# The end of the first attention: half of the outputs turned, projected and added between the last groups, the last weights by TensorE

## The chip, the cores and the metric

One core of one Trainium2 chip runs the whole program as one launch. The metric is device time in microseconds (us): the median over runs of the program's time on the chip. Beside it one execution was taken by the hardware profiler; all rows below are of that execution. PE is TensorE (PEld its weight loads), DVE is VectorE, ACT is ScalarE, POOL is GpSimd and SP is SyncE.

## The reference, cut to what matters

The program computes four pre-norm layers of 2 x 1024 tokens with 128 features, each an attention and a feed-forward part. The change is in the attention of the first layer, which has 16 heads of 8 features:

```python
x = x + _L0_attn_ref(_layernorm(x), w_attn, b_attn, w_proj, b_proj)
...
qkv = hidden_states @ w_attn + b_attn
q, k, v = jnp.split(qkv, 3, axis=-1)
...
mask = jnp.where(delta > 0, (-ALPHA * log_d).astype(dtype), 0)
mask = jnp.where(delta < 0, -jnp.inf, mask)
```

Here delta is the key's position minus the query's, and log_d the logarithm of delta + 1. A query sees itself and the keys after it, and the mask takes the logarithm of the distance off the scores, which is the same as multiplying each exponential by a weight 1/(distance + 1). Then come softmax, the product with v, the projection by w_proj with its bias, and the residual add. The feed-forward part of the layer begins with a layer norm of the result.

## The kernel before, in words

Tokens lie in 16 tiles of 128, in 4 chunks of 512 (`CH`); chunks 0 and 1 are the first sequence (1024 tokens), chunks 2 and 3 the second. `l0_attn` (from L173) works through 8 units (`UNITS`): one sequence and 4 heads each, units 0 to 3 for the first sequence, 4 to 7 for the second. A unit has 12 groups (`GROUPS`, `NG`): for the first 512 queries the key tiles 7 down to 0 (groups 0 to 7), for the second 512 the key tiles 7 down to 4 (groups 8 to 11). The columns of a group are the queries that see the key tile: 512, 384, 256 and 128 in groups 4 to 7 and again in groups 8 to 11. A group has two halves of two heads.

The steps of a half: `scores_by_key` (TensorE, L503) makes the scores of 128 keys against the queries; `exp` (ScalarE, L598) makes the exponentials. The weight by distance is applied in one of two ways, which `shares` (L287) chooses beforehand for each half by estimated costs: either GpSimd multiplies the exponentials (`weigh`, L423), and TensorE adds a causal mask to the scores where the tile lies on the diagonal (L515, two bf16 matmuls per half); or TensorE adds the weight's logarithm to the scores (L510 and L511, four matmuls per half from the rounded parts `log_high` and `log_low`). `BY_POOL` holds the halves that GpSimd weighs. In unit 7 these are both halves of groups 7, 8 and 11 and one half each of groups 5, 6, 9 and 10, among others.

After a group `times_v` (TensorE, L532) multiplies it with the values and adds up in bank 7 of PSUM. After groups 7 and 11 the sum is complete for 512 queries: ScalarE takes it (`take_num`, L606), TensorE turns it (`turn_num`, L541), and VectorE divides by the row sums (`divide`, L689 and L692) into `o`, which is the tile `xn` of the layer norm.

The order is one list, `schedule`, written out by due times; each engine runs through it and does its own steps in order. `times_v` of a group is due 7 halves after its first half (`LAG` 3), so the last scores (group 11 of unit 7) are followed on TensorE by `turn_num` of the first 512 queries, `times_v` of groups 8 to 11, and `turn_num` of the second 512. Four PSUM banks (3 to 6) go round among scores and turns; banks 0 to 2 serve the row maxima of the next unit and are not used any more at the end of unit 7.

Behind the list stands the end of the part. TensorE turns `o` for chunks 0 to 3 (L552), then projects each chunk by `wo` (L557); ScalarE copies each turned chunk into `oT` (L621), one buffer, so a copy waits for the projection before it; VectorE adds the projection to the residual x (L703). After each add `after(dve, c)` does the next norm's statistics of that chunk (L94, L98) and the normalisation of the chunk before (L106), which waits for the reciprocal root that GpSimd makes (L117, L119). The next part's first transposes on TensorE (L152) wait for the fourth add.

```python
        for c in range(NC):
            act.wait_ge(o_turned, c + 1)
            if c:
                act.wait_ge(y_mm, c)
            nc.scalar.activation(oT, m.ps[:, c, :], ACT.Copy).then_inc(oT_set, 1)
```

Of the kernel before, what the change touches and what calls it, by code (L numbers as in the profile page):

```python
# [17 lines left out]
P = 128  # L18
# [154 lines left out]
def l0_attn(nc, m, A, sem, sb, norm):  # L173
# [45 lines left out]
    oT = numT[:, 0, :]  # L219
# [68 lines left out]

    def shares():

        by_pool, pool, gone = set(), 0.0, 0.0
        for h in range(UNITS * HALVES):
            n = h // 2 % NG
            k = 2 * width(n)
            gone += 1.75 * k
            if pool + (1500 if diagonal(n) else 0) <= gone:
                by_pool.add(h)
                pool += 80 + 2.25 * k
        return by_pool  # L300
# [144 lines left out]
    def tensor(pe):  # L445
# [98 lines left out]
        do = {"max": scores_by_query, "turn_max": turn_maxima, "exp": scores_by_key, "times_v": times_v, "turn_num": turn_numerators}  # L544
        for what, u, n in schedule():
            if what in do:
                do[what](u, n)
        pe.wait_ge(max_set, 2 * NP * UNITS)
        for c in range(NC):
            pe.wait_ge(o_set, min(UNITS * QC, (c // QC + 1) * G * QC))  # L550
            for j in range(TPC):
                mm = nc.tensor.transpose(m.ps[:, c, j * P:(j + 1) * P], o[:, c * TPC + j, :], m.ident[:, :])  # L552
            mm.then_inc(o_turned, 1)
        for c in range(NC):
            pe.wait_ge(oT_set, c + 1)
            for j in range(TPC):
                mm = nc.tensor.matmul(m.ps[:, c, j * P:(j + 1) * P], oT[:, j * P:(j + 1) * P], wo[:, :], start=True, stop=True)  # L557
            mm.then_inc(y_mm, 1)

    def scalar(act):  # L560
# [52 lines left out]
        do = {"exp": exp, "take_num": take_numerators, "take_max": take_maxima}  # L613
        for what, u, n in schedule():
            if what in do:
                do[what](u, n)
        for c in range(NC):
            act.wait_ge(o_turned, c + 1)
            if c:
                act.wait_ge(y_mm, c)  # L620
            nc.scalar.activation(oT, m.ps[:, c, :], ACT.Copy).then_inc(oT_set, 1)  # L621

    def vector(dve, after):
# [71 lines left out]
        do = {"max": maximum, "split": split_maxima, "divide": divide}  # L695
        for what, u, n in schedule():
            if what in do:
                do[what](u, n)
        for c in range(NC):
# [4 lines left out]
            after(dve, c)  # L704

# [1887 lines left out]
```

## Time and profile before

| what | value |
|---|---|
| median of 3 runs | 1112.68 us (1106.85 to 1120.25) |
| the profiled execution | 1102.42 us |
| its span (first to last instruction) | 1100.3 us |
| PE busy | 896.0 us (81%) |
| DVE busy | 665.8 us (61%) |
| POOL busy | 512.2 us (47%) |
| ACT busy | 427.8 us (39%) |

Busy times are of the whole span, over stages with different limits. In the timeline a row gives the start in us from the span's start, the length of a merged run of equal instructions, the engine, the line of the kernel, the operation, what it writes and reads, and their count; in brackets stands how long the engine was idle before and what ended it.
### The profile page before, as it was taken

Reading aid. Unit: us, or ns where it says so; the run is one execution under the profiler, and the core shown is the slowest. Engines: PE = TensorE matmul, PEld = TensorE weight load, DVE = VectorE, ACT = ScalarE, POOL = GpSimd, SP = SyncE. Lnnn points to the kernel's source line nnn. Section 1 sums busy time; section 2 is a strip of 40 time slices with the busy share of each in tenths; the row PEclk is TensorE's granted clock in tenths of the full one; section 3 lists DMA queues with packets and bytes.
Section 4 is the critical chain, followed back from the end, with each engine's and each line's share of the span. In section 5 each row is a group of like instructions: output and inputs, shape, how many; then the busy total and the mean of one; then the engine's idle time right before and its main releaser. Section 6 shows DMA issues by size and latency. Waiting matters only on the chain. (4 is left out here: it accounts for less than half of the span.)

```text
span 1100.3 us, 17965 instructions
## 1 busy us (share of the span) xinstructions
PE 896.0 (81%) x6334; PEld 606.8 (55%) x6334; DVE 665.8 (61%) x1876; ACT 427.8 (39%) x1024; POOL 512.2 (47%) x463
## 2 busy tenths in 40 slices
PE   4668999999999867267899699994998987389992
PEld 2122333333333356155566588994895756389982
DVE  6767778686872075879687656778003666533334
ACT  2323665565666441113111276774334211032220
POOL 5425888888898831053222344555200001156661
PEclk9657999899999988758799799997999998599997
DMA  4800110110000000001000000302000001266764
GB/s 146 257 1 1 31 31 2 30 30 19 13 2 24 1 22 8 0 15 40 1 2 1 10 21 10 134 9 77 1 1 1 1 10 30 89 188 216 217 196 145
DMA packets 38893, 55.95 MB, mean 51 GB/s; under 512 B 6954, under 2 KB 26290, under 8 KB 38678
## 3 DMA queue, kind: packets, MB, share of 16 engines
q1 hardware_dynamic: 36310, 49.70, 14.9%
q0 software_dynamic: 2496, 5.12, 1.6%
q8 instruction: 52, 0.85, 0.3%
q14 instruction: 35, 0.29, 0.1%
HBM read 43.66 MB, written 10.94 MB: 50 GB/s over the span
## 5 line engine op out<-in xcount | busy, mean ns | idle before, releaser
L423 POOL TENSOR_TENSOR arena<-arena 128x1024 f32<-128x1024 f32 (+3 forms) x105 | 201.0, 1946 | 42.4 <-ACT arena L598 42.3
L665 DVE CUSTOM_DVE_ANT_0 ps<-ps,arena 128x512 f32<-128x512 f32 (+3 forms) x256 | 148.7, 640 | 45.3 <-PE ps L480 44.4
L598 ACT ACTIVATE arena<-ps 128x512 f32<-128x512 f32 (+3 forms) x320 | 137.3, 491 | 89.4 <-PE ps L511 58.1
L480 PE MATMUL ps<-arena 48*128 48x512 bf16 (+3 forms) x384 | 103.9, 371 | 24.9 <-DVE arena L665 15.9
L117 POOL TENSOR_SCALAR vareps<-meanvar 128x4 f32<-128x4 f32 x32 | 7.9, 246 | 213.2 <-DVE meanvar L98 213.2
L503 PE MATMUL ps<-arena 51*128 51x512 bf16 (+3 forms) x384 | 76.0, 349 | 6.0 <-DMA arena<-arena 5.2
L2075 PE MATMUL ps<-arena 128*128 128x128 f32 x624 | 79.9, 284 | 0.0
L480 PEld LDWEIGHTS ps<-arena 48*128 48x128 bf16 x384 | 28.3, 95 | 91.3 <-DVE arena L665 55.1
L2075 PEld LDWEIGHTS ps<-arena 128*128 128x128 f32 x624 | 76.4, 200 | 0.0
L152 PE MATMUL ps<-ident,xn 128*128 128x128 f32 x128 | 26.0, 352 | 59.4 <-DVE x L921 19.9
L532 PE MATMUL ps<-arena 128*9 128x512 f32 (+3 forms) x640 | 67.7, 495 | 3.9 <-POOL arena L423 3.9
L661 DVE TENSOR_REDUCE arena<-ps 128x1 f32<-128x512 f32 (+3 forms) x128 | 55.8, 483 | 22.7 <-PE ps L480 22.1
L423 POOL TENSOR_TENSOR xnT<-xnT,arena 128x1024 f32<-128x1024 f32 (+1 forms) x28 | 52.6, 1898 | 30.1 <-ACT xnT L598 30.1
L1401 PEld LDWEIGHTS ps<-arena 128*128 128x128 f32 x512 | 62.1, 192 | 2.7
L2241 DVE TENSOR_TENSOR arena<-ps,arena 128x512 f32<-128x512 f32 x39 | 27.0, 691 | 60.5 <-PE ps L2075 59.7
L1401 PE MATMUL ps<-arena 128*128 128x128 f32 x512 | 62.3, 275 | 0.0
L503 PEld LDWEIGHTS ps<-arena 51*128 51x128 bf16 x384 | 20.6, 94 | 73.3 <-ACT arena L598 30.3
L165 ACT ACTIVATE xnT<-ps 128x512 f32<-128x512 f32 x32 | 18.7, 595 | 106.9 <-PE ps L152 99.9
L2035 POOL DMA_INDIRECT expert_rows<-arena x39 | 38.5, 988 | 45.0 <-ACT arena L2123 44.4
L2022 POOL DMA_INDIRECT arena<-token_rows,arena x39 | 37.9, 973 | 37.8 <-DVEq L2223 25.4
L152 PEld LDWEIGHTS ps<-ident,xn 128*128 128x128 f32 x128 | 19.6, 183 | 62.7 <-issue 43.0
L2109 ACT ACTIVATE arena<-ps 128x512 f32<-128x512 f32 x39 | 23.3, 597 | 74.3 <-PE ps L2075 74.3
(341 smaller groups left out, 2081.0 us busy)
## 6 DMA issues: line engine op xcount, KB each, us to landing
arena<-in_L_ffn_w SPq DMA_DIRECT2D x39, 512.0 KB, 3.7
arena<-scratch SPq DMA_DIRECT2D x32, 192.0 KB, 4.0
arena<-in_L_ffn_w SPq DMA_DIRECT2D x16, 256.0 KB, 3.4
scratch<-arena SPq DMA_DIRECT2D x12, 256.0 KB, 4.4
arena<-expert_rows SPq DMA_DIRECT2D x8, 256.0 KB, 4.9
scratch<-arena SPq DMA_DIRECT2D x4, 384.0 KB, 5.0
scratch<-arena SPq DMA_DIRECT2D x12, 128.0 KB, 4.3
x<-in_x SPq DMA_DIRECT2D x4, 256.0 KB, 3.9
```

The costliest lines, as they stand in the source:

```text
L152: last = nc.tensor.transpose(m.ps[:, self.banks[n % len(self.banks)], j * P:(j + 1) * P], m.xn[:, n * TPC + j, :], m.ident[:, :])
L423: nc.gpsimd.tensor_tensor(e, e, weight[:, at:at + k].unsqueeze(1).broadcast_to([P, 2, k]), ALU.mult).then_inc(weighed, 1)
L480: nc.tensor.matmul(m.ps[:, (2 * k + e) % MAX_BANKS, 0:wd], qs[rows, u % BUFS, pair, i * P:(i + 1) * P], ks[rows, u % BUFS, pair, first:fir ...
L503: mm = nc.tensor.matmul(m.ps[:, bank, 0:wd], ks[rows, u % BUFS, p, kt * P:(kt + 1) * P], qs[rows, u % BUFS, p, CH * qc:CH * qc + wd], star ...
L532: mm = nc.tensor.matmul(m.ps[PAD * h:PAD * h + HD + 1, 7, 0:wd], vones[:, b * TB + kt, u % G * GH + h, :], probs(u * NG + n)[:, h, 0:wd], ...
L598: nc.scalar.activation(probs(g)[:, 2 * p + e, 0:wd], m.ps[:, BANK[h, e], 0:wd], ACT.Exp, scale=SCALE).then_inc(exps, 1)
L661: nc.vector.tensor_reduce(negrest[:, h, i:i + 1], scores, AX.X, ALU.max, negate=True).then_inc(max_set, 1)
L665: nc.vector.tensor_tensor_reduce(out=scores, in0=scores, in1=before[:, 0:wd], scale=-1.0, scalar=negrest[:, h, i:i + 1] if i < TPC else 3e ...
L1401: mm = nc.tensor.matmul(m.ps[:, 4 + n % 2, j * P:(j + 1) * P], hT[:, n % 2, f, j * P:(j + 1) * P], w2c[:, e % 2, f, :], start=False, stop= ...
L2022: nc.gpsimd.indirect_dma_start(xg[:, s % RING, :], None, m.token_rows, bass.IndirectOffsetOnAxis(ap=token_i[:, s:s + 1], axis=0),).then_in ...
L2035: nc.gpsimd.indirect_dma_start(m.expert_rows, bass.IndirectOffsetOnAxis(ap=target_i[:, s:s + 1], axis=0), y[:, s % RING, :], None,).then_i ...
L2075: mm = nc.tensor.matmul(m.ps[:, 2 * (s % 2) + half, f * P:(f + 1) * P], w_up[:, s % WBUFS, at + f * P:at + (f + 1) * P], xgT[:, s % 2, :], ...
```

## The change

`shares` no longer gives GpSimd any of the last 8 halves of unit 7 (groups 8 to 11), so TensorE adds the logarithm there. The turn of chunks 0 and 1 moves ahead of `times_v` of group 9 of unit 7, their projections ahead of `times_v` of group 11, ScalarE's copies of them ahead of the last `take_num`, and VectorE's adds with their statistics and normalisation ahead of the last `divide`. `oT` becomes four buffers, which lie in `logw` and `masked`, and the copy's wait for the projection before it is dropped. The other two chunks follow after the list as before.

```diff
@@ -216,7 +216,8 @@
     rest = numT
     rec = sb("l0a_rec", [P, 2, TPC * GH])
     o = m.xn
-    oT = numT[:, 0, :]
+
+    oT = [a[:, n * CH:(n + 1) * CH] for a in (logw, masked) for n in range(S // CH)]
 
     scratch = A["scratch"]
     parts_out = [sem(f"l0a_parts_out{b}") for b in range(B)]
@@ -286,6 +287,9 @@
         qc, kt = GROUPS[n]
         return kt // TPC == qc
 
+
+    LAST_BY_POOL = UNITS * HALVES - 8
+
     def shares():
 
 
@@ -294,7 +298,7 @@
             n = h // 2 % NG
             k = 2 * width(n)
             gone += 1.75 * k
-            if pool + (1500 if diagonal(n) else 0) <= gone:
+            if pool + (1500 if diagonal(n) else 0) <= gone and h < LAST_BY_POOL:
                 by_pool.add(h)
                 pool += 80 + 2.25 * k
         return by_pool
@@ -541,21 +545,34 @@
                 mm = nc.tensor.transpose(m.ps[:, bank, j * P:(j + 1) * P], numT[:, k % 2, j * P:(j + 1) * P], m.ident[:, :])
             mm.then_inc(num_turned, 1)
 
-        do = {"max": scores_by_query, "turn_max": turn_maxima, "exp": scores_by_key, "times_v": times_v, "turn_num": turn_numerators}
-        for what, u, n in schedule():
-            if what in do:
-                do[what](u, n)
-        pe.wait_ge(max_set, 2 * NP * UNITS)
-        for c in range(NC):
-            pe.wait_ge(o_set, min(UNITS * QC, (c // QC + 1) * G * QC))
+        def turn_outputs(c):
+            pe.wait_ge(o_set, (c // QC + 1) * G * QC)
             for j in range(TPC):
                 mm = nc.tensor.transpose(m.ps[:, c, j * P:(j + 1) * P], o[:, c * TPC + j, :], m.ident[:, :])
             mm.then_inc(o_turned, 1)
-        for c in range(NC):
+
+        def project(c):
             pe.wait_ge(oT_set, c + 1)
             for j in range(TPC):
-                mm = nc.tensor.matmul(m.ps[:, c, j * P:(j + 1) * P], oT[:, j * P:(j + 1) * P], wo[:, :], start=True, stop=True)
+                mm = nc.tensor.matmul(m.ps[:, c, j * P:(j + 1) * P], oT[c][:, j * P:(j + 1) * P], wo[:, :], start=True, stop=True)
             mm.then_inc(y_mm, 1)
+
+        do = {"max": scores_by_query, "turn_max": turn_maxima, "exp": scores_by_key, "times_v": times_v, "turn_num": turn_numerators}
+        for what, u, n in schedule():
+
+            if (what, u, n) == ("times_v", UNITS - 1, NG - 3):
+                pe.wait_ge(max_set, 2 * NP * UNITS)
+                for c in range(NC // B):
+                    turn_outputs(c)
+            if (what, u, n) == ("times_v", UNITS - 1, NG - 1):
+                for c in range(NC // B):
+                    project(c)
+            if what in do:
+                do[what](u, n)
+        for c in range(NC // B, NC):
+            turn_outputs(c)
+        for c in range(NC // B, NC):
+            project(c)
 
     def scalar(act):
         def high(n):
@@ -611,14 +628,18 @@
             nc.scalar.activation(mrows[:, u % 2, :], bank[0:GH * 3, :], ACT.Copy).then_inc(mrows_set, 1)
 
         do = {"exp": exp, "take_num": take_numerators, "take_max": take_maxima}
+        def take_outputs(c):
+            act.wait_ge(o_turned, c + 1)
+            nc.scalar.activation(oT[c], m.ps[:, c, :], ACT.Copy).then_inc(oT_set, 1)
+
         for what, u, n in schedule():
+            if (what, u, n) == ("take_num", UNITS - 1, QC - 1):
+                for c in range(NC // B):
+                    take_outputs(c)
             if what in do:
                 do[what](u, n)
-        for c in range(NC):
-            act.wait_ge(o_turned, c + 1)
-            if c:
-                act.wait_ge(y_mm, c)
-            nc.scalar.activation(oT, m.ps[:, c, :], ACT.Copy).then_inc(oT_set, 1)
+        for c in range(NC // B, NC):
+            take_outputs(c)
 
     def vector(dve, after):
         def left_of_high(n):
@@ -692,16 +713,22 @@
             nc.vector.tensor_tensor(o[:, t0:t0 + TPC, g * GH * HD:(g + 1) * GH * HD].rearrange("p t (h e) -> p t h e", e=HD),
                                     turned[:, :, :, 0:HD], r.unsqueeze(3).broadcast_to([P, TPC, GH, HD]), ALU.mult).then_inc(o_set, 1)
 
-        do = {"max": maximum, "split": split_maxima, "divide": divide}
-        for what, u, n in schedule():
-            if what in do:
-                do[what](u, n)
-        for c in range(NC):
+        def add(c):
             dve.wait_ge(y_mm, c + 1)
             dve.wait_ge(m.biased, norm.biased_value(c))
             xs = m.x[:, c * TPC:(c + 1) * TPC, :]
             nc.vector.tensor_tensor(xs, m.ps[:, c, :].rearrange("p (j d) -> p j d", d=D), xs, ALU.add).then_inc(x_done, 1)
             after(dve, c)
+
+        do = {"max": maximum, "split": split_maxima, "divide": divide}
+        for what, u, n in schedule():
+            if (what, u, n) == ("divide", UNITS - 1, QC - 1):
+                for c in range(NC // B):
+                    add(c)
+            if what in do:
+                do[what](u, n)
+        for c in range(NC // B, NC):
+            add(c)
 
 
     m.spent += [(p_mm, 2 * NC), (high_set, 2 * NC), (rest_set, 2 * NC), (mid_set, 2 * NC), (low_set, 2 * NC), (v_mm, NC), (v_set, NC),
```

## Rows read from the trace of the kernel before

**Rows 1.** Waits, 363 to 394.4 us: us in total, times, longest us

```profile
PEld ps L532 <- POOL arena L423: 5.3, 6, 1.7
```

**Rows 2.** Stretches: length, busy PE, PEld, DVE, ACT, POOL; granted clock, DMA share, GB/s

```profile
375.00:381.70 6.70, 3.94 (x39) 1.27 (x38) 0.55 (x2) 0.60 (x2) 4.86 (x5) 0.94 0.01 2
381.00:384.20 3.20, 3.16 (x15) 3.16 (x16) 0.55 (x2) 0.60 (x1) 0.00 (x0) 0.50 0.00 0
394.50:401.40 6.90, 4.75 (x15) 3.81 (x16) 5.88 (x17) 4.22 (x6) 3.73 (x4) 0.51 0.31 84
```

**Rows 3.** Timeline of POOL, last eight weighings of unit 7

```profile
369.45 10.41 POOL L423 TENSOR_TENSOR arena<-arena 128x256 f32<-128x256 f32 x8
```

**Rows 4.** Timeline of PE: first instruction of steps, units 6 and 7

```profile
342.76 0.23 PE L503 MATMUL ps<-arena 51*128 51x128 bf16 x2
...
343.52 0.23 PE L503 MATMUL ps<-arena 51*128 51x128 bf16 x2
...
355.89 0.39 PE L503 MATMUL ps<-arena 51*128 51x512 bf16 x2
...
357.35 0.39 PE L503 MATMUL ps<-arena 51*128 51x512 bf16 x2
...
367.50 0.39 PE L503 MATMUL ps<-arena 51*128 51x512 bf16 x2
...
368.57 0.83 PE L532 MATMUL ps<-arena 128*9 128x384 f32 x8
...
369.34 0.34 PE L503 MATMUL ps<-arena 51*128 51x384 bf16 x2
...
370.50 0.34 PE L503 MATMUL ps<-arena 51*128 51x384 bf16 x2
...
370.99 0.62 PE L532 MATMUL ps<-xnT,arena 128*9 128x256 f32 x8
...
371.54 0.28 PE L503 MATMUL ps<-arena 51*128 51x256 bf16 x2
...
371.98 0.33 PE L503 MATMUL ps<-arena 51*128 51x256 bf16 x2
...
372.90 0.41 PE L532 MATMUL ps<-arena 128*9 128x128 f32 x8
...
373.24 0.23 PE L503 MATMUL ps<-arena 51*128 51x128 bf16 x2
...
373.62 0.23 PE L503 MATMUL ps<-arena 51*128 51x128 bf16 x2
...
374.72 0.66 PE L541 MATMUL ps<-ident,arena 128*128 128x128 f32 x4 [0.65 <-ACT arena L606]
```

**Rows 5.** Timeline of all engines at the end of the part

```profile
381.04 1.11 PE L541 MATMUL ps<-ident,arena 128*128 128x128 f32 x4 [0.72 <-ACT arena L606]
...
382.19 0.26 DVE L689 RECIPROCAL arena<-ps 128x16 f32<-128x16 f32 x1 [6.20 <-PE ps L541]
382.48 0.29 DVE L692 TENSOR_TENSOR xn<-ps,arena 128x128 f32<-128x128 f32 x1
383.04 0.60 ACT L621 ACTIVATE arena<-ps 128x512 f32<-128x512 f32 x1 [2.06 <-PE ps L552]
...
384.85 1.06 PE L557 MATMUL ps<-arena 128*128 128x128 f32 x8
385.94 0.69 DVE L703 TENSOR_TENSOR x<-ps,x 128x512 f32<-128x512 f32 x1 [3.17 <-PE ps L557]
...
387.87 0.67 DVE L703 TENSOR_TENSOR x<-ps,x 128x512 f32<-128x512 f32 x1
...
390.77 0.68 DVE L703 TENSOR_TENSOR x<-ps,x 128x512 f32<-128x512 f32 x1
...
393.69 0.68 DVE L703 TENSOR_TENSOR x<-ps,x 128x512 f32<-128x512 f32 x1
...
394.47 1.89 PE L152 MATMUL ps<-ident,xn 128*128 128x128 f32 x8 [2.86 <-issue]
```

## The prediction

> **What bounds the kernel now.** The chain that ended last, on the page, is of no help here: it reaches back only into the last layers. So I read the end of the first attention by itself: first who waited for whom, then busy times by stretch, then the timeline of TensorE and VectorE, to see what runs when.
>
> The waits [rows 1] show TensorE's `times_v` held up by GpSimd's weighing: 5.3 us in six waits between 363 and 394.4 us. The stretch 375 to 381.7 us [rows 2] shows the same from the other side: GpSimd is busy for 4.86 of 6.70 us and TensorE for 3.94. GpSimd is the late one, because it is a queue: the eight merged weighings that start at 369.45 [rows 3] are the last eight of unit 7, two of group 7 and six of groups 8 to 11; they end at 369.45 + 10.41 = 379.86, while TensorE has issued its last scores at 373.62 [rows 4].
>
> After that the bound changes. From the first residual add at 385.94 VectorE goes from add to add without a gap [rows 5]: 1.93 us for an add with its statistics (385.94 to 387.87), 2.92 us where a normalisation of the chunk before is in it (390.77 to 393.69). The last add ends at 393.69 + 0.68 = 394.37, and TensorE starts the next layer's transposes at 394.47. So this end has two stages: GpSimd sets the first, VectorE's queue the second. All that counts for the change is when the fourth add ends; everything later hangs on it.
>
> **The change part by part.** *Weights by TensorE.* Six halves lose their weighing: both of group 8, one of 9, one of 10, both of 11. GpSimd then ends with group 7, and `times_v` of groups 8 to 11 waits only for ScalarE. In its place each of these halves gets four log matmuls and loses its two mask matmuls. By start-to-start gaps [rows 4], a half with logs against one with a mask takes: 512 columns 357.35 − 355.89 = 1.46 against (368.57 − 367.50)/2 = 0.54; 384 columns 370.50 − 369.34 = 1.16 against 0.49; 256 columns 372.90 − 371.98 = 0.92 against 371.98 − 371.54 = 0.44; 128 columns 343.52 − 342.76 = 0.76 against 0.38. Added: 2 × 0.92 + 0.67 + 0.48 + 2 × 0.38 = 3.75 us of TensorE. This is not hidden: in this stretch the gaps of before are already TensorE's own instructions back to back. Its bounds are 0 (if ScalarE's exponentials turn out to set the pace) and 3.75; I take 3.75, because the rows for each width are there.
>
> *TensorE up to the first projection.* Group 8's first half still starts at 367.50. The start of group 11's first half, 373.24, moves by 1.84 + 0.67 + 0.48 = 2.99 to 376.23. From there to the turn of the numerators took 374.72 − 373.24 = 1.48; with logs half of 0.38 more, 1.67: 377.90. The turn of four tiles is 0.66 (377.90 to 378.56). `times_v` takes 0.77, 0.55 and 0.34 us for 384, 256 and 128 columns (369.34 − 368.57, 371.54 − 370.99, 373.24 − 372.90), so by the same step about 0.98 for 512: 379.54. The eight moved transposes, `turn_outputs` of chunks 0 and 1, cost at most 2 × 0.66: 380.86. `times_v` of groups 9 and 10: 382.18. ScalarE's two moved copies (0.60 each [rows 5]) begin after the first four transposes and end near 381.5, under those two groups; without that cover the first projection would start at most 0.6 later. A projection takes 385.94 − 384.85 = 1.09 until VectorE can add: 383.27.
>
> *The moved adds.* They now stand ahead of the last `divide` in VectorE's queue, with all that hangs on them: add, four statistics, four aggregations, then after the second add the normalisation of chunk 0. What is queued behind is the last divide; who waits for it is TensorE with chunks 2 and 3. First add 383.27, second 385.20; with the normalisation the divide starts at 385.20 + 2.92 = 388.12. Its own inputs are ready sooner: after the second projection (about 384.2) come 0.34 for group 11, 0.60 for ScalarE's take and 0.66 for the turn, about 385.9. So the divide is late by 2.2 us because of the adds, and against before, where it started at 382.19, by 5.93. It ends 388.12 + (382.48 + 0.29 − 382.19) = 388.70. GpSimd's reciprocal roots for chunk 0 are no hold-up, since GpSimd has been idle since group 7.
>
> *The rest.* Chunk 2 then needs its turn (0.66), copy (0.60), projection (1.09) and about 0.12 for the hand-overs: its add starts at 391.17. The next add follows after 2.92 at 394.09 and ends at 394.77. The dropped wait of a copy for the projection before it, made possible by four buffers in place of one, lets copy 3 follow copy 2, but VectorE is busy with chunk 2 for 2.92 us meanwhile, so it is worth nothing. No DMA is added or moved, and SP's and POOL's queues keep their order.
>
> At full clock the fourth add thus ends at 394.77 against 394.37: +0.40 us. Put shortly: VectorE starts 2.67 sooner, but has the divide (0.58) and a new gap of 2.47 us in its row.
>
> *The clock.* Between the turn at 385.9 and the divide's end at 388.7 TensorE has nothing to do. In the trace of before it idled for 2.86 us ahead of the transposes at 394.47, and the granted clock of 394.5 to 401.4 is 0.51, the level of 1.2 GHz; it was also 0.50 from 381.0 to 384.2, after TensorE had been busy 3.94 of 6.70 us [rows 2, 5]. At that level four turns took 1.11 in place of 0.66 [rows 4, 5]; the projection has no row at it, so its loss lies between 0 and 1.09 (twice as long), and I take 1.0. The cost lies between 0 and 1.54; the nearest row, an idle of 2.86 us, says that the clock falls, so I take 0.45 + 1.0 = 1.45.
>
> The Trainium skill speaks against the change here: in "TensorE: Matmul & The Clock Gate", section "HAM oscillation — how this bites in real kernels", waits between bursts of matmuls put the clock back, and the next burst starts slow. The idle before 394.47 and the 0.51 after it agree. By that rule the sum is +1.85, without it +0.40.
>
> Sum: 0.40 + 1.45 = +1.85 us. Against the profiled execution of 1102.42 us (span 1100.30 and 2.12 around it) that is 1104.3. The median shown, 1112.68, lies 10.26 above it, which no row explains (other executions took longer); I add the difference to the median: 1114.5 us.
>
> **The rivals.** *The end gets faster (−1 to −5 us).* For it: the low clock of 394.5 to 401.4 could be spared, since chunks 2 and 3 now keep TensorE busy closer to the next layer; the eight L152 transposes there took 1.89 us at that level, and if the 4.75 us of TensorE work in that stretch were half as long, and 1.7 of it on the path, the total would be 0.40 − 1.7 = −1.3. If besides the log matmuls hide under ScalarE (0 in place of 3.75), another 3.35 goes, and the end is at −4.65: 1108.0 us. Against it: the rows show the log halves back to back, and TensorE still waits for VectorE's normalisation ahead of L152.
>
> *TensorE is slow before the first projection (slower).* One mechanism: the clock falls before 383.3, as it did at 381 in before, and stays low to the end of the stage. Then the turns of chunks 0 and 1 cost 0.9 more and the first projection 1.0, so every add shifts by 1.9, on top of 1.85: +3.75, 1116.4 us. It decides from the place where the granted clock of 378 to 383.3 is under about 0.75. Against it: the waits for GpSimd that went ahead of the fall in before are gone.
>
> *It doesn't do what it says.* If the divide were not held by the adds, it would start at 385.9, and the fourth add would end 2.2 sooner: +1.85 − 2.2 = −0.35, 1112.3 us. The order of VectorE's program speaks against it.
>
> **How the numbers follow.** Forecast (−0.5 to +3 us): 0.6. Faster rival: 0.18. Slower rival: 0.15. Divide not held, or something else: 0.07. All of these lie within 1% of 1112.68 (11.1 us), which is about what a measurement can tell from no change. The one thing that could leave it is the measurement itself: the three runs lie 5.8 below and 7.6 above their median. That gives 0.05 faster, 0.91 the same, 0.04 slower. The range takes the rivals from −4.65 to +3.75 and, since the time is a median of such runs, some 3 us more at either end: 1106 to 1121.
>
> **What would show it.** Right: GpSimd's last weighing ends before 373; `times_v` waits for GpSimd no more; group 11's second half is issued near 377; the first add near 383.3 and the last divide near 388, with its numerators turned some 2 us before; a gap of 2.5 to 4 us on VectorE between the divide and the third add; the fourth add ends between 394.8 and 396.3. Wrong: the divide before 386.5 (then the queue is not what costs), the first add before 381 (then the log matmuls were hidden), a granted clock near 1 through 388 to 401, or a difference of over 3 us that comes from outside 367 to 402.

## The result, and the profile after

The changed kernel takes 1111.01 us (median of 22 runs, 1103.60 to 1122.62) against 1104.14 for the kernel before (22 runs, 1098.31 to 1121.31). The ratio is 1.0045 with a 95% interval of 1.0025 to 1.0066: slower by about 5 us (2.8 to 7.3). The ratio leaves out executions that took over 1.5% longer than the shortest of their kernel (2 of the 22 before, 5 of the 22 after), which is why it is smaller than the quotient of the two medians. The forecast was +1.85 us. The difference is within 1%, as forecast, but 1.85 lies below the interval.

The profiled execution after the change has a span of 1106.8 us. TensorE's wait for GpSimd is nearly gone, as forecast: against the 5.3 us of [rows 1], these are two of the waits of the changed kernel between 360 and 392.4 us (engine and line, whom it waited for, us in total, times, longest):

```profile
PE ps L551 <- DVE xn L713: 2.9, 1, 2.9
...
PEld ps L536 <- POOL arena L427: 1.2, 3, 0.7
```

Of the 1.2 us that are left for GpSimd, 0.4 fall behind 364.3, where group 8 starts; in the kernel before it was 4.4 from that place on. The line that matters now is the first: TensorE waits 2.9 us for the last divide. The stretches of the changed kernel (length, busy PE, PEld, DVE, ACT, POOL, then granted clock, DMA share, GB/s) answer to [rows 2]:

```profile
372.00:378.50 6.50, 6.39 (x61) 3.64 (x61) 0.55 (x2) 3.33 (x11) 0.00 (x0) 1.00 0.01 3
385.30:388.70 3.40, 3.40 (x17) 3.17 (x16) 0.00 (x0) 2.34 (x4) 0.00 (x0) 0.50 0.00 0
392.20:402.30 10.10, 7.74 (x23) 6.13 (x24) 7.12 (x20) 5.42 (x8) 3.74 (x4) 0.50 0.23 60
```

TensorE is busy for 6.39 of 6.50 us where it had waited for GpSimd, with the clock at 1.00. Then comes the idle, and behind it the clock is at 0.50 for 385.3 to 388.7. The timeline of the changed kernel, with the rows that answer to [rows 3 to 5] (L507 is a score, L545 the turn of numerators, L536 `times_v`, L551 the turn of outputs, L557 the projection, L710 and L713 the divide, L720 the residual add):

```profile
364.31 0.39 PE L507 MATMUL ps<-arena 51*128 51x512 bf16 x2
...
366.26 1.42 POOL L427 TENSOR_TENSOR arena<-arena 128x256 f32<-128x256 f32 x2
...
372.93 0.23 PE L507 MATMUL ps<-arena 51*128 51x128 bf16 x2
...
374.62 0.66 PE L545 MATMUL ps<-ident,arena 128*128 128x128 f32 x4
...
375.21 1.05 PE L536 MATMUL ps<-arena 128*9 128x512 f32 x8
...
376.18 1.09 PE L551 MATMUL ps<-ident,xn 128*128 128x128 f32 x8
...
378.40 2.05 PE L557 MATMUL ps<-arena 128*128 128x128 f32 x16
379.60 0.69 DVE L720 TENSOR_TENSOR x<-ps,x 128x512 f32<-128x512 f32 x1 [3.70 <-PE ps L557]
...
381.51 0.66 PE L545 MATMUL ps<-ident,arena 128*128 128x128 f32 x4 [0.72 <-ACT arena L623]
381.52 0.66 DVE L720 TENSOR_TENSOR x<-ps,x 128x512 f32<-128x512 f32 x1
...
384.42 0.25 DVE L710 RECIPROCAL arena<-ps 128x16 f32<-128x16 f32 x1
384.70 0.29 DVE L713 TENSOR_TENSOR xn<-ps,arena 128x128 f32<-128x128 f32 x1
...
385.05 1.75 PE L551 MATMUL ps<-ident,xn 128*128 128x128 f32 x8 [2.89 <-DVE xn L713]
385.99 0.60 ACT L633 ACTIVATE arena<-ps 128x512 f32<-128x512 f32 x1 [4.53 <-PE ps L551]
...
386.64 3.04 PE L557 MATMUL ps<-arena 128*128 128x128 f32 x16
...
388.75 0.69 DVE L720 TENSOR_TENSOR x<-ps,x 128x512 f32<-128x512 f32 x1 [3.75 <-PE ps L557]
...
391.68 0.68 DVE L720 TENSOR_TENSOR x<-ps,x 128x512 f32<-128x512 f32 x1
...
392.46 1.94 PE L152 MATMUL ps<-ident,xn 128*128 128x128 f32 x8 [2.79 <-issue]
```

Group 8's first half starts at 364.31 and the fourth add ends at 391.68 + 0.68 = 392.36. I call this stretch the end stage: 28.05 us. In the profile before it went from 367.50 to 394.37 [rows 4, 5]: 26.87. In these two profiles the change costs 1.2 us there, 0.7 less than the forecast, while all executions together say 5. What the experiments had to find is the difference.

### The profile page after: what moved, and what is told of

The parts are those of the page before. It is cut to its first block and busy times, and to the rows that moved or that the text cites. A ratio compares the mean times of both kernels' runs of the same rounds, so it can differ in the third digit from the quotient of the medians.

```text
span 1106.8 us, 17982 instructions
## 1 busy us (share of the span) xinstructions
PE 902.1 (82%) x6346; PEld 613.5 (55%) x6346; DVE 664.2 (60%) x1876; ACT 428.4 (39%) x1024; POOL 505.0 (46%) x457
## 5 line engine op out<-in xcount | busy, mean ns | idle before, releaser
L427 POOL TENSOR_TENSOR arena<-arena 128x1024 f32<-128x1024 f32 (+3 forms) x99 | 192.1, 1977 | 41.0 <-ACT arena L615 40.8
L507 PE MATMUL ps<-arena 51*128 51x512 bf16 (+3 forms) x384 | 75.8, 346 | 6.0 <-DMA arena<-arena 5.2
L536 PE MATMUL ps<-arena 128*9 128x512 f32 (+3 forms) x640 | 69.1, 506 | 0.8 <-POOL arena L427 0.8
L2268 DVE TENSOR_TENSOR arena<-ps,arena 128x512 f32<-128x512 f32 x39 | 27.0, 692 | 65.6 <-PE ps L2102 40.9
L507 PEld LDWEIGHTS ps<-arena 51*128 51x128 bf16 x384 | 20.5, 94 | 74.0 <-ACT arena L615 31.9
L1293 DVE TENSOR_TENSOR arena<-ps,arena 128x512 f32<-128x512 f32 x64 | 39.7, 682 | 17.3 <-PE ps L1175 17.3
```

The costliest lines, as they stand in the source:

```text
L427: nc.gpsimd.tensor_tensor(e, e, weight[:, at:at + k].unsqueeze(1).broadcast_to([P, 2, k]), ALU.mult).then_inc(weighed, 1)
L507: mm = nc.tensor.matmul(m.ps[:, bank, 0:wd], ks[rows, u % BUFS, p, kt * P:(kt + 1) * P], qs[rows, u % BUFS, p, CH * qc:CH * qc + wd], star ...
L536: mm = nc.tensor.matmul(m.ps[PAD * h:PAD * h + HD + 1, 7, 0:wd], vones[:, b * TB + kt, u % G * GH + h, :], probs(u * NG + n)[:, h, 0:wd], ...
L1293: nc.vector.tensor_tensor(at[:, t % 2, g, :].rearrange("p (j q) -> p j q", q=P), m.ps[:, g, :].rearrange("p (j q) -> p j q", q=P), causal[ ...
```

## The experiments

Each profile has its own start, so I count from group 8's first score matmul. All numbers below are us after it; where the same kernel was profiled several times, the profiles with the shortest and the longest end stage stand there.

| kernel | GpSimd's last weighing ends | last turn starts | last divide starts | first add | third add | end stage |
|---|---|---|---|---|---|---|
| before, shortest of 6 profiles | 10.88 | 12.06 | 12.75 | 15.41 | 20.24 | 23.86 |
| before, longest of 6 | 12.37 | 13.55 | 14.25 | 18.55 | 23.39 | 26.99 |
| changed, shortest of 5 | 3.38 | 17.20 | 20.11 | 15.30 | 24.44 | 28.05 |
| changed, longest of 5 | 1.88 | 17.22 | 20.13 | 15.32 | 24.69 | 28.30 |
| weights alone | 3.39 | 13.96 | 14.66 | 17.32 | 22.15 | 25.76 |
| order alone | 12.39 | 14.73 | 17.64 | 12.82 | 22.19 | 25.79 |
| changed, divide after first add | 1.63 | 17.22 | 17.91 | 15.31 | 21.33 | 24.94 |
| order alone, divide after first add | 12.38 | 14.72 | 15.41 | 12.81 | 18.83 | 22.44 |
| before, with a delay | 10.89 | 12.06 | 12.76 | 16.30 | 21.13 | 24.73 |
| chunks 0 and 1 early | 10.88 | 12.06 | 12.75 | -3.50 | 17.16 | 19.75 |
| the same, last 4 halves by TensorE | 8.30 | 11.48 | 12.18 | -3.50 | 15.35 | 17.94 |

**The weights alone.**

```diff
-            if pool + (1500 if diagonal(n) else 0) <= gone:
+            if pool + (1500 if diagonal(n) else 0) <= gone and h < UNITS * HALVES - 8:
```

> The kernel before with one part of the change: GpSimd weighs none of the last 8 halves, the order of the end stays. I call 'the end stage' the time from the first score matmul of group 8 of unit 7 to the end of the fourth residual add: 26.87 us before (367.50 to 394.37), 28.05 after the change (364.31 to 392.36). Theory Q (VectorE's queue and TensorE's extra matmuls, a local cost): TensorE's 3.75 us of log matmuls are on the path but GpSimd's tail goes, so the end stage is 26.2 to 27.1, about as before. Rival W (waiting for GpSimd was the bound): the end stage loses most of the 5.3 us of waits, 22 to 24 us. In time against before: Q within 2 us, W 3 to 5 us faster.

The end stage is 25.76: the wait for GpSimd was not worth its 5.3 us, since the last turn starts at 13.96 and not sooner than in any profile of before (12.06 to 13.55). Theory Q holds in kind, 0.4 below its range. The granted clock was 1.00 here from the last turn of unit 6 to the first add. The one profile of before that has the same shows 25.32 (sorted by clock further below), so like for like the weights alone cost 0.4 there. The ratio against before is 1.0035 (1.0000 to 1.0070): about 4 us, not Q's 2.

**The order alone.** The changed kernel, with GpSimd's share given back:

```diff
-            if pool + (1500 if diagonal(n) else 0) <= gone and h < LAST_BY_POOL:
+            if pool + (1500 if diagonal(n) else 0) <= gone:
```

> The changed kernel with GpSimd's share as before: only the order of the end is changed. Theory Q: the moved transposes and projections fall into TensorE's waits for GpSimd, the log matmuls are gone; by rows, first add 12.7 us after group 8's start, divide 4.9 us later, fourth add's end at 24.2: end stage 24 to 25 us, 2 to 3 us faster than before and 3 to 4 us faster than the change. Rival W: GpSimd's tail delays the last divide, end stage 27 to 29 us, no better than the change. Rival L (the loss is in later stages, whatever the end does): time against before stays at about +5 us though the end stage is shorter.

The end stage is 25.79, 0.8 above Q's range and 2.3 below the change. In the timeline of this kernel the divide's inputs are turned at 379.58 but it starts at 382.49, behind two adds and a normalisation; then TensorE's turn of chunks 2 and 3 takes 1.97 us for eight transposes, against 1.09 for the eight at 376.18 in the changed kernel, because the clock is low (0.50 from 382.4 to 389.2):

```profile
364.85 0.39 PE L507 MATMUL ps<-arena 51*128 51x512 bf16 x2
...
379.58 0.66 PE L545 MATMUL ps<-ident,arena 128*128 128x128 f32 x4 [0.72 <-ACT arena L623]
...
382.49 0.25 DVE L710 RECIPROCAL arena<-ps 128x16 f32<-128x16 f32 x1
...
383.12 1.97 PE L551 MATMUL ps<-ident,xn 128*128 128x128 f32 x8 [2.89 <-DVE xn L713]
...
387.04 0.69 DVE L720 TENSOR_TENSOR x<-ps,x 128x512 f32<-128x512 f32 x1 [3.97 <-PE ps L557]
```

The ratio is 1.0028 (0.9996 to 1.0059), 0.0027 or some 3 us below that of the change in the same session (1.0055). That is about the 2.3 us by which the end is shorter, but the intervals overlap, and the time is not below before. It leans towards rival L and doesn't show it.

**The divide between the adds.** The changed kernel, on VectorE:

```diff
             if (what, u, n) == ("divide", UNITS - 1, QC - 1):
-                for c in range(NC // B):
-                    add(c)
+                add(0)
             if what in do:
                 do[what](u, n)
-        for c in range(NC // B, NC):
+        for c in range(1, NC):
             add(c)
```

> The changed kernel with one step of VectorE moved: the last divide goes between the first and the second add, so that it waits for one add and not for two and a normalisation. Theory Q: the divide starts near its inputs (turned at 17.9 us after group 8's start in the changed kernel), the third add needs no gap, fourth add's end 3 us sooner: end stage 24.5 to 25.5 us, 2 us below before. Rival C (the clock at the end sets the length, not the queue): 27 to 28 us as in the change. Rival L: time stays about 5 us over before all the same.

The timeline of this kernel:

```profile
366.36 0.39 PE L507 MATMUL ps<-arena 51*128 51x512 bf16 x2
...
383.58 0.66 PE L545 MATMUL ps<-ident,arena 128*128 128x128 f32 x4 [0.72 <-ACT arena L623]
...
384.27 0.26 DVE L710 RECIPROCAL arena<-ps 128x16 f32<-128x16 f32 x1 [0.59 <-PE ps L545]
...
384.77 0.68 DVE L720 TENSOR_TENSOR x<-ps,x 128x512 f32<-128x512 f32 x1
...
387.69 0.68 DVE L720 TENSOR_TENSOR x<-ps,x 128x512 f32<-128x512 f32 x1
...
390.61 0.69 DVE L720 TENSOR_TENSOR x<-ps,x 128x512 f32<-128x512 f32 x1
```

The divide now starts 0.69 after its turn (383.58 to 384.27), as in before, and not 2.91 after it. The third add follows the second without a gap (384.77 to 387.69 is 2.92, an add with statistics and a normalisation). The end stage is 24.94, inside Q's range and 3.2 under the mean of five profiles of the change. The divide starts 2.2 sooner (17.91 against 20.11), which is the cost of VectorE's queue. The step from the divide to the third add is 0.9 shorter besides (3.42 against 4.33), since the idle of 2.89 us is gone and the granted clock was 1.00 through the whole end stage. So the low clock was part of the length and not all of it: rival C falls. But the ratio is 1.0040 (1.0010 to 1.0070) all the same.

**The change again.**

> The changed kernel once more, nothing edited. Theory Q: the end stage is again 28.0, within 0.5 or with the 1 to 1.5 us of a low clock. What lies behind the fourth add took 705.9 us before (394.37 to 1100.30) and 714.4 after the change (392.36 to 1106.80). Rival L (the change makes the later stages longer each time): 713 us or more again. If those 8.5 us belong to the single execution: anywhere between 703 and 716, with the low stretches of the clock at other places.

End stage 28.08, and 710.57 us behind the fourth add, against 714.42 the first time. So part of the difference belonged to the single execution, but not all. The ratio was 1.0055 (1.0024 to 1.0087).

**Before again, twice.** So far every edited kernel had been longer behind the fourth add than the one profile of before.

> The kernel before, nothing edited, as a kernel of its own. So far five profiles (the change twice, and three variants) have 710.6 to 714.4 us behind the fourth add, against 705.9 in the one profile of before, and 161.1 to 161.3 against 157.8 us in the third layer's attention. Theory N (before's first profile had a lucky clock in the later layers): 709 to 715 us behind the fourth add here too, the attention at 161, and a ratio of 1.000. Rival L (the later layers are really slower after any of the edits): 703 to 708 us, the attention at 157 to 159, ratio 1.000.

> The kernel before again, for a further profile. Theory N: about 709 to 715 us behind the fourth add. Rival L: 703 to 708 us as in its first profile.

The two answer differently. (What the expectations call the third attention is `l3_attn`, the attention of the fourth layer; from here on it is called the last attention.) The first has 712.16 us behind the fourth add and 161.3 in the last attention, which is N; the second 707.25 and 158.0, which is L. The first one's ratio is 1.0009 (0.9964 to 1.0054), as it must be. So this kernel has both lengths. The second profile showed something else, which bears on the local question. Its timeline of the end stage, and one stretch of it:

```profile
367.75 0.39 PE L503 MATMUL ps<-arena 51*128 51x512 bf16 x2
...
379.81 0.66 PE L541 MATMUL ps<-ident,arena 128*128 128x128 f32 x4 [0.72 <-ACT arena L606]
...
383.16 0.69 DVE L703 TENSOR_TENSOR x<-ps,x 128x512 f32<-128x512 f32 x1 [2.08 <-PE ps L557]
...
390.92 0.68 DVE L703 TENSOR_TENSOR x<-ps,x 128x512 f32<-128x512 f32 x1
```

```profile
380.50:384.20 3.70, 2.95 (x27) 2.72 (x26) 1.55 (x5) 1.19 (x2) 0.00 (x0) 1.00 0.00 0
```

The end stage here is 391.60 - 367.75 = 23.85, 3.0 less than the profile on which I had built. Two things make it up. The last turn starts 12.06 after group 8 in place of 13.54 (379.81 - 367.75 against 381.04 - 367.50), because GpSimd ends 1.5 sooner. And from the turn to the first add it takes 383.16 - 379.81 = 3.35 in place of 385.94 - 381.04 = 4.90 [rows 5], because the clock is at 1.00 where it had been at 0.50 [rows 2].

**A delay alone.** The kernel before, on TensorE:

```diff
-            for j in range(TPC):
+            for j in range(TPC * (3 if c == NC - 1 else 1)):
+                j = j % TPC
                 mm = nc.tensor.transpose(m.ps[:, c, j * P:(j + 1) * P], o[:, c * TPC + j, :], m.ident[:, :])
```

> The kernel before with the transposes of chunk 3 issued three times in place of once, so that everything behind them starts some 1.2 us later (less where the clock is up) and nothing else differs. Rival L in its form 'a shift of the end is enough': the later layers lose several us, as in the change, time against before +4 to +6 us. Theory N and theory Q: the shift alone, +0.8 to +2 us in the end stage and in time.

The first add is 0.89 later than in the profiles of before with the same GpSimd and the clock up (16.30 against 15.41), and the end stage is 24.73, less than the mean of before (25.41, below). Yet the ratio is 1.0046 (1.0008 to 1.0084), and the last attention takes 161.1. One profile says little, since before has 161.3 at times too, but the ratio leans to L. The granted clock of the executions says the same: 0.8797 in the mean of 12 here against 0.8854 for 24 of before in the same session. Neither VectorE's queue nor the weights are touched here, so it seems that longer later layers come without the change's own edits as well.

**Both parts of the better order.** The two edits above, GpSimd's share given back and the divide after the first add, in one kernel.

> The changed order with GpSimd's share as before, and the last divide between the first and the second add. Theory Q: the two savings add up in part: end stage 23 to 24.5 us against 26.9 before and 25.8 with the order alone, 24.9 with the divide alone. Rival L: the time is still 2 to 5 us over before, because the later layers are slower in each edited kernel. Theory Q without L: 2 to 4 us faster than before.

The end stage is 22.44, below Q's range and 5.7 under the change; the clock was up through all of it, and the profile of before that is like it in this and in GpSimd's end (12.35) has 25.32. The ratio is 0.9990 (0.9957 to 1.0023), no difference from before; behind the fourth add lie 715.06 us.

**Chunks 0 and 1 early.** They have been ready since unit 3, so nothing forces them to the end. On TensorE and ScalarE the same calls move into the middle of unit 7; on VectorE the adds move and make statistics alone. GpSimd's share is given back here too, by the edit shown above:

```diff
...
-            if (what, u, n) == ("times_v", UNITS - 1, NG - 3):
+            if (what, u, n) == ("times_v", UNITS - 1, 1):
...
-            if (what, u, n) == ("times_v", UNITS - 1, NG - 1):
+            if (what, u, n) == ("times_v", UNITS - 1, 3):
...
-            if (what, u, n) == ("take_num", UNITS - 1, QC - 1):
+            if (what, u, n) == ("exp", UNITS - 1, (5, 0)):
...
-            after(dve, c)
+            following.statistics(dve, c)
...
-            if (what, u, n) == ("divide", UNITS - 1, QC - 1):
+            if (what, u, n) == ("divide", UNITS - 1, 0):
                 for c in range(NC // B):
                     add(c)
             if what in do:
                 do[what](u, n)
+        for c in range(NC // B):
+            following.normalise(dve, c)
```

> Chunks 0 and 1 are turned, projected, added and their statistics made in the middle of unit 7, where TensorE and VectorE wait for GpSimd; their normalisation comes after the last divide, under chunk 2's projection. GpSimd's share is as before. Theory Q: only chunks 2 and 3 are left behind the last divide (15.3 us after group 8's start in the first profile of before), so the fourth add ends some 5 us later, at 20 to 21 us, or 18 to 19 where the clock is not low: 3 to 5 us less than before. Rival M (the moved 3 us of TensorE are not hidden in unit 7): the time from the first score to group 8 grows by 2 to 3 us over the 292 to 294 so far and half the gain goes. Rival L (the later layers in their longer pattern, 161 us for the third attention): 712 to 715 us behind the fourth add, and time only 0 to 2 us under before; if the shorter pattern comes, 705 to 708 and 5 us under.

The end stage is 19.75, with a stretch of low clock between the last turn and the third add:

```profile
388.60:392.00 3.40, 3.40 (x16) 3.17 (x17) 1.92 (x8) 2.13 (x4) 0.17 (x1) 0.51 0.00 0
```

The time from the first score to group 8, 289.6 to 294.2 in six profiles of before, is 300.75 here, but 296.52 in the next kernel, which has the same code up to group 8. That range is too wide to decide, for it holds some 280 us of other work. Counted from the last turn of unit 6, group 8 starts after 16.56 us here and 16.51 in the next kernel, against 12.1 to 13.9 in the other sixteen profiles (13.8 to 13.9 in four that have as long a stretch of low clock there). So rival M is right: the moved work is not hidden and costs 2.6 to 2.7 us in both. The ratio is 0.9979 (0.9939 to 1.0018).

**The same, with the last 4 halves by TensorE.** The next kernel differs from this one in `shares` alone:

```diff
-            if pool + (1500 if diagonal(n) else 0) <= gone:
+            if pool + (1500 if diagonal(n) else 0) <= gone and h < UNITS * HALVES - 4:
```

> As e6_early, and GpSimd weighs none of the last 4 halves (groups 10 and 11) instead of the last 8 of the change. Theory Q: GpSimd's last weighing ends 2.7 us sooner and TensorE pays 0.48 + 2 x 0.38 = 1.24 us, so the end stage is about 1.4 us shorter than e6_early's. Rival W2 (TensorE is then the late one): no gain.

The timeline of this kernel:

```profile
366.06 0.69 DVE L720 TENSOR_TENSOR x<-ps,x 128x512 f32<-128x512 f32 x1 [11.27 <-PE ps L557]
...
369.56 0.39 PE L507 MATMUL ps<-arena 51*128 51x512 bf16 x2
...
381.04 0.66 PE L545 MATMUL ps<-ident,arena 128*128 128x128 f32 x4 [0.72 <-ACT arena L623]
...
382.23 2.13 DVE L106 TENSOR_SCALAR xn<-x,meanvar,rstd 128x128 f32<-128x128 f32 x8
...
384.91 0.69 DVE L720 TENSOR_TENSOR x<-ps,x 128x512 f32<-128x512 f32 x1 [0.55 <-PE ps L557]
...
386.84 0.66 DVE L720 TENSOR_TENSOR x<-ps,x 128x512 f32<-128x512 f32 x1
```

The two normalisations at 382.23 lie under chunk 2's turn, copy and projection, and the two last adds follow 1.93 apart. GpSimd ends 2.6 sooner than in the first early version, and the end stage is 17.94, 1.8 shorter. Of this only 0.6 belong to the weights, the last turn at 11.48 in place of 12.06. The other 1.2 lie between that turn and the third add, 3.87 in place of 5.10, where the clock is 1.00 here and was low there. So the sum came near Q's 1.4, but mostly for another reason, the clock. The ratio is 0.9962 (0.9925 to 0.9999): this version is below the change and, if only just, below the kernel before.

**More profiles of both.**

> The kernel before, for a fourth profile: end stage 23.9 to 26.9 us by where the low clock falls; behind the fourth add 706 to 707 with the third attention at 158 (two of three profiles so far), or 712 with it at 161 (one of three).

> The changed kernel, for a third profile: end stage 28.1 us, as twice before, if a stretch of low clock falls on the idle ahead of the last divide's outputs, 26.5 to 27 if not; behind the fourth add 710 to 715 with the third attention at 161, as in all seven edited kernels so far.

> The kernel before, fifth profile. If the short pattern of low clock in the later layers goes with this kernel (three of four profiles so far): third attention 158, behind the fourth add 705 to 709. If it is chance: 161 and 710 to 716 as likely as not. End stage 23.9 to 27.

> The kernel before, sixth profile, with the same expectation as n5_before: third attention 158 if the short pattern goes with this kernel, 158 or 161 alike if it is chance; end stage 23.9 to 27.

> The changed kernel, fourth profile. End stage 28.0 to 28.3 as three times before. If the long pattern goes with the change (three of three): third attention 161, 710 to 716 behind the fourth add; if it is chance, 158 and 705 to 709 as likely as not.

> The changed kernel, fifth profile, with the same expectation as e9_again: end stage 28.0 to 28.3; third attention 161 if the long pattern goes with the change, 158 or 161 alike if it is chance.

The end stage of before in all six profiles: 26.88, 25.54, 23.86, 26.99, 25.32, 23.86, mean 25.41. Of the change in five: 28.05, 28.08, 28.30, 28.13, 28.08, mean 28.13. That is 2.72 us between the means, and no profile of either reaches into the other's.

Two stretches of low clock sort the six values of before:

| before, end stage | clock up from the last turn to the first add | low there |
|---|---|---|
| clock up between the last turn of unit 6 and group 8 | 25.32 | 26.88, 26.99 |
| low there | 23.86, 23.86 | 25.54 |

Here is one profile of either row, from that turn to group 8: the first profile of before, and the second of its repeats:

```profile
354.33:367.50 13.17, 11.36 (x84) 4.21 (x84) 0.55 (x2) 6.79 (x18) 13.17 (x7) 1.00 0.00 1
```

```profile
353.88:367.75 13.87, 13.87 (x83) 5.05 (x84) 0.55 (x2) 7.01 (x18) 13.87 (x7) 0.78 0.00 1
```

In the second TensorE is busy all the time and starts group 8 0.7 us later after that turn, while GpSimd works on without a gap in both. So the end stage, counted from group 8, comes out some 1.5 us shorter in the lower row, of which only 0.1 to 1.0 is left when one counts from the last turn of unit 6. From there before takes 38.7 us in the mean (37.7 to 40.1) and the change 40.6 (40.2 to 41.9): 1.9 us. The cost of the change in this place is therefore 1.9 to 2.7 us, by the mark that one takes. In the change the clock was low between the last turn and the third add in all five profiles.

The last attention of before: 157.8, 161.3, 158.0, 158.0, 161.3, 158.0; of the change: 161.3, 161.1, 161.1, 161.3, 161.3. Its code is the same. Here are its rows in the first profile of before, in the second profile of before, in the changed kernel and in the last of the early versions (columns as above):

```profile
760.35:918.15 157.80, 140.65 (x896) 112.16 (x896) 62.40 (x134) 46.38 (x66) 15.55 (x16) 0.96 0.05 17
```

```profile
760.10:921.40 161.30, 144.19 (x896) 115.30 (x896) 62.37 (x134) 46.38 (x66) 15.57 (x16) 0.93 0.05 17
```

```profile
763.14:924.43 161.29, 144.13 (x896) 115.27 (x896) 62.42 (x133) 46.42 (x66) 15.56 (x16) 0.93 0.05 17
```

```profile
751.80:909.80 158.00, 140.80 (x896) 112.27 (x897) 62.45 (x134) 46.42 (x66) 15.57 (x16) 0.96 0.05 17
```

Same instructions, 3.5 us more of them on TensorE, clock 0.93 in place of 0.96: the clock is low once more near the end of the stage. The stage ahead of it, the third layer's feed-forward part, goes with it. It is 146.4 to 146.5 us in the five profiles with the short attention and 148.1 to 150.7 in the thirteen with the long one, here in the first profile of before and in the changed kernel:

```profile
613.94:760.35 146.41, 132.81 (x864) 120.02 (x864) 106.79 (x290) 92.90 (x347) 74.19 (x132) 0.92 0.10 35
```

```profile
612.55:763.14 150.59, 136.82 (x864) 123.71 (x864) 105.68 (x290) 93.06 (x347) 75.59 (x132) 0.89 0.10 34
```

All that lies behind the fourth add is 705.9, 712.2, 707.3, 709.1, 712.6 and 707.9 us in before (mean 709.2) and 714.4, 710.6, 716.2, 715.3 and 712.6 in the change (mean 713.8). So the later layers have a shorter and a longer pattern of low clock; before shows the shorter one in four of six profiles, the change in none of five, and the other seven edited kernels in one of seven (the last of the early ones, which is also the fastest). The profiles come from several chips, and on three of them both patterns were seen, so the chip doesn't decide it.

The profiles are few, but every execution has its mean granted clock on record. In the session of the second measurement of the change it is 0.8801 over 12 executions of the change and 0.8848 over 35 of before; the first measurement of the change has 0.8804 over the 17 that its ratio counts. With the two levels 1.00 and 0.50 this means, as an estimate, some 11 us more at the low level in an execution of the change, which would cost up to half of that where TensorE sets the pace. So the lower clock goes with the change and is hardly a chance of its five profiles.

## Why the prediction was wrong

**The changed end was forecast well.** Counted from group 8's start, forecast against the first profile: first add 15.77 and 15.29; divide 20.62 and 20.11; the divide late by 2.2 behind the adds, and 20.11 against 17.91 in the kernel that lets it pass; third add at low clock 25.12 and 24.44; end 28.72 and 28.05. TensorE's 2.99 us for the logs of groups 8 to 10 were 2.88 (372.93 - 364.31 = 8.62 against 373.24 - 367.50 = 5.74). Behind the idle ahead of the divide's outputs the clock was low, in every one of the five profiles, and at that level the projection took 388.75 - 386.64 = 2.11 to the add, against 379.60 - 378.40 = 1.20: 0.91 where I had taken 1.0.

**The first step that failed is the base.** It reads: "At full clock the fourth add thus ends at 394.77 against 394.37: +0.40 us." The first number is at full clock, the second is not. The end stage of before in that profile held the low stretch from 381.0 to 384.2 that stood in my own [rows 2]. I charged the low clock to the changed kernel and left it in the base as if it belonged there always. With the clock up and GpSimd as late as in the base, before shows 25.32, so the comparison like for like would have been 27.27 against 25.32: +1.95 and not +0.40. Since the clock is low in three of six profiles of before and in all of the change, the whole sum should have been 28.72 against the mean of 25.41: +3.3 us. The measured difference of the end stages is 28.13 - 25.41 = 2.72. My 1.85 was nearer to it than the base deserved, for the base was 1.5 too long and the forecast end 0.6 too long as well.

**The larger step that failed is a term put at nothing.** The prediction says: "All that counts for the change is when the fourth add ends; everything later hangs on it." So whatever lies behind the fourth add counted as equal in both kernels. Of the measured 5 us, 1.9 to 2.7 lie in the end of the attention; the other 2.3 to 3.1 (with the interval, 0 to 5.4) lie elsewhere, and the means of the profiles put 4.6 behind the fourth add. I had named "a difference of over 3 us that comes from outside 367 to 402" as a thing that would make the prediction wrong, and gave it no price. The runs show what it is: the longer pattern of low clock in the later layers, 713.8 us against 709.2 in the profiles, and a mean granted clock of 0.880 against 0.885 in the executions. Why one pattern comes and not the other stays open. Before has both, so it is no fixed cost of the change. The mere delay has the lower clock as well, in 12 executions, without any edit of VectorE's queue or the weights. The order with the divide let pass had the longer pattern in its profile and yet a time equal to that of before.

**The time itself.** The forecast of 1114.5 us and the range of 1106 to 1121 were added to a median of three runs, 1112.68; 22 runs put it at 1104.14. That 1111.01 lies in the range is luck: the base was 8.5 us too high.

**The rivals.** The faster end fell: the log matmuls were not hidden, and the clock behind 392.2 was 0.50 again. TensorE slow before the first projection fell too: the clock was 1.00 from 372 to 378.5 and from 378 to 383.3. That the divide would not be held fell with the divide at 20.11. Two rivals were missing: an end of before that is shorter than its one profile, and longer layers behind it.

**The parts of the change.** By the table, the weights alone gain nothing (25.76 against a mean of 25.41, and against 25.32 at the same clock), since TensorE's log matmuls fill the time that GpSimd's tail gives back. With the order of the change on top, the last turn goes from 13.96 to 17.20, for the moved turns and projections now stand ahead of it in TensorE's queue without a wait to fall into, and the divide waits 2.2 more behind the adds. Where GpSimd keeps its share, the same moves put the last turn off by only 1.2 (14.73 against 13.54), since part of them falls into its waits: the two parts of the change took each other's gain. The order alone, with the divide let pass, is shorter than before (22.44).

## What to carry to other kernels

Before a stage of one profiled execution serves as the base of a sum, look up its granted clock and the waits that it may share with chance, and put both sides of the sum at the same level. A second and a third profile of the unchanged kernel showed 1.3 and 3.0 us of play in the stage on which the sum was built. Check too that the mark from which a stage is counted does not move with the clock: here 2.7 us by one mark were 1.9 by another. When work is moved ahead of a critical step on an in-order queue, count all that hangs on it (here two adds drag statistics and a normalisation along) and let the critical step pass as soon as its inputs are there. And where a result has been ready for long, move it far, into a stage with waits to fill, and not just a few steps ahead into the end itself; here that stage had too few of them and grew by 2.6 us, which took back part of the gain.

## What the runs showed of the hardware that was not expected

The same code in the same kernel took 157.8 or 161.3 us for its last attention from one execution to the next, by one more stretch of low clock. In all eighteen profiles of the study it was 157.8 to 158.0 or 161.1 to 161.3, and nothing between, and the part ahead of it was 146.4 to 146.5 or 148.1 to 150.7 with it. The end stage of the unchanged kernel had two values for GpSimd's last weighing as well, 10.88 to 10.92 or 12.35 to 12.37 us after group 8, three profiles each. The reason wasn't tried, but the clock tells the two apart. The earlier value stands in the three profiles where the clock was low between the last turn of unit 6 and group 8, the later one in the three where it was up. The edited kernels sort the same way: 1.88 in the one profile of the change with low clock there and 3.36 to 3.38 in the four without.
